# A state-space mixer and expert layer: units ordered by batch row, with weights split in rings and the outer stages placed inside the slots

## The edit

The three stages become one program of slots. Units run through all 8 groups of one row, then the next row, so that a row's sums over the groups stay in SBUF (`acc`) and need no scratch tensor. The weights no longer stay in SBUF: during the first row each tile is loaded raw, split, used and stored to DRAM in its split form (`store_wc`, `store_wo`), and in the other rows it is loaded split (`load_wc`, `load_wo`) into a ring of 6 tiles and one of 3 output pieces. Raw pieces pass through a ring of 4. The input steps of the next row and the expert steps of the row before are placed in single slots (`place`, `open_slot`); those of the first row come ahead of the first pair, those of the last row after the last. The transposed input of a row is written straight to `xT`, and not by way of DRAM.

The tiles and their order:

```diff
+NW, NO, NRAW = 6, 3, 4
...
+        brought = {k: [] for k in SLOTS}
+        for k in SLOTS:
+            keys = [("x", k + 3), ("g", k + 3)] if is_pair(k + 3) else []
+            if extra_of(k + 1):
+                keys.append(extra_of(k + 1))
+            brought[k] = [w_at[key] for key in keys]
...
         for k in SLOTS:
-            for g, j in tile_pieces[k]:
-                raw_at["t", g, j] = len(raw_at)
-            if k in out_piece:
-                raw_at["o", *out_piece[k]] = len(raw_at)
+            if 0 <= k + 1 < BS:
+                raw_at["o", k + 1] = len(raw_at)
+            for n in brought[k]:
+                if is_split(*w_by[n]):
+                    raw_at["t", n] = len(raw_at)
         raw_by = {n: key for key, n in raw_at.items()}
...
+        raw_slot = {raw_at["o", k + 1]: k for k in SLOTS if 0 <= k + 1 < BS}
+        raw_slot.update({raw_at["t", n]: k for k in SLOTS for n in brought[k] if is_split(*w_by[n])})
```

SyncE (`load_cum` and `load_ec` now hold the waits that stood ahead of their calls):

```diff
+                def load_raw(n):
+                    kind, i = raw_by[n]
+                    if n >= NRAW:
+                        old_kind, old = raw_by[n - NRAW]
                         if old_kind == "t":
-                            sp.wait_ge(wc_lo, CTILES * old_g + old_j + 1)
+                            sp.wait_ge(wc_lo, split_n[old])
                         else:
-                            sp.wait_ge(wo_lo, XC * old_g + old_j + 1)
+                            sp.wait_ge(wo_lo, old + 1)
+                    src = a["wo"][i, :, :] if kind == "o" else a["wc"][tile_of(*w_by[i]), :, :]
+                    sp.dma_start(raw[:, n % NRAW, :], src).then_inc(raw_in[n % NRAW], 16)
+
+                def store_wc(n):
+                    sp.wait_ge(wc_lo, split_n[n])
+                    sp.dma_start(dr["wc"][tile_of(*w_by[n]), :, :],
+                                 Wc[:, n % NW, :, :, :].rearrange("p l k c -> p (l k c)").bitcast(F32)
+                                 ).then_inc(wc_out[n % NW], 16)
...
+                def load_wo(q):
+                    piece = q % BS
+                    sp.wait_ge(wo_out[piece % NO], 16 * (piece // NO + 1))
+                    sp.wait_ge(o_mm, q - NO + 1)
+                    sp.wait_ge(wo_out[q % NO], 16 * len(range(q % NO, BS, NO)))
...
                 for k in SLOTS:
+                    if is_pair(k + 2) and k >= 1:
+                        if k + 2 >= BS:
+                            load_wo(k + 2)
+                    for n in raw_at.values():
+                        if n >= NRAW and raw_slot[n] == k + 1:
+                            load_raw(n)
+                    for n in brought[k - 1] if k - 1 in brought else []:
+                        if is_split(*w_by[n]):
+                            store_wc(n)
+                    if 0 <= k < BS:
+                        store_wo(k)
...
                     if k >= 0 and is_pair(k + 3):
-                        sp.wait_ge(intra, k + 1)
                         load_cum(k + 3)
                     if k >= 0 and is_pair(k + 1):
-                        sp.wait_ge(yi_ok, k + 1)
                         load_ec(k + 1)
...
+                    for n in brought[k + 1] if k + 1 in brought else []:
+                        if not is_split(*w_by[n]):
+                            load_wc(n)
```

VectorE's copy to the high part stands last in slot k, GpSimd's low part first in slot k+1:

```diff
-                    for piece in tile_pieces[k]:
-                        hi_c(*piece)
+                    for n in brought[k]:
+                        if is_split(*w_by[n]):
+                            hi_c(n)
...
-                    if k - 1 in tile_pieces:
-                        for piece in tile_pieces[k - 1]:
-                            lo_c(*piece)
+                    for n in brought[k - 1] if k - 1 in brought else []:
+                        if is_split(*w_by[n]):
+                            lo_c(n)
```

TensorE, the added steps of a slot (the other engines have theirs in the same slots or the next):

```diff
+                pe.wait_ge(consts, 5)
+                pe.wait_ge(par_in, 64)
+                pe.wait_ge(ffn_in, 64)
...
+                    if k in at["pd"]:
+                        dt_product(at["pd"][k])
+                    if k in at["x_norm"]:
+                        turn_x(at["x_norm"][k])
+                    if k in at["pr"]:
+                        sum_decay("pr", at["pr"][k])
+                    if k in at["pc"]:
+                        sum_decay("pc", at["pc"][k])
+                    if k in at["pq"]:
+                        turn_cum(at["pq"][k])
+                    if k in at["ff"]:
+                        expert(at["ff"][k])
+                    if k in at["fl"]:
+                        turn_low(at["fl"][k])
+                    if k in at["fr"]:
+                        route(at["fr"][k])
+                    if k in at["ft"]:
+                        turn_f(at["ft"][k])
```

More of the change, by code:

```diff
@@ L32, with layer @@
 SCALING = 32.0 / 16.0
+NR = E + ER
 NARR = 3
 DT, DL, NEG = range(NARR)
-def phase_inputs(nc, a, dr):
+NW, NO, NRAW = 6, 3, 4
+SOFT = 11
+def layer(nc, a, dr, out):
     with ExitStack() as ctx:
@@ L431, in phase_mixer @@
         eps_t = sb("eps_t", [P, CH])
+        junk = sb("junk", [P, 1])
+        wdt = sb("wdt", [P, KT, HEADS])
+        bias_b = sb("bias_b", [P, HEADS])
+        a_b = sb("a_b", [P, HEADS])
+        xnT = sb("xnT", [P, 2, KT, P])
+        i_stats = sb("i_stats", [P, CH, 6])
+        i_mv = sb("i_mv", [P, CH, 2])
+        i_rs = sb("i_rs", [P, CH])
+        z = sb("z", [P, SEQ])
+        e = sb("e", [P, SEQ])
+        va = sb("va", [P, SEQ])
+        vb = sb("vb", [P, SEQ])
+        vm = sb("vm", [P, SEQ])
+        base = sb("base", [P, KT, HID])
+        rl = sb("rl", [P, KT, NR])
+        lb = sb("lb", [ER, HID])
+        base_b = sb("base_b", [P, HID])
+        eidx = sb("eidx", [P, E])
+        f_stats = sb("f_stats", [P, CH, 3, 6])
+        f_mv = sb("f_mv", [P, CH, 3, 2])
+        f_rs = sb("f_rs", [P, CH, 3])
+        rout = sb("rout", [P, CH, NR])
+        top = sb("top", [P, CH, 8])
+        idx = sb("idx", [P, CH, 8], U32)
+        idxf = sb("idxf", [P, CH, 8])
+        gap = sb("gap", [P, CH, 1])
+        ex = sb("ex", [P, CH, 1])
+        wt = sb("wt", [P, CH, 3])
+        wf = sb("wf", [P, CH, 3, E])
+        lowT = sb("lowT", [ER, 2, P])
         pA = [pb("pA0"), pb("pA1")]
@@ L455, in phase_mixer, with sems @@
-        SLOTS = range(-5, NPAIR + 2)
+        def sems(n, name):
+            return [sem(f"{name}{i}") for i in range(n)]
+        wc_in, wc_out = sems(NW, "wc_in"), sems(NW, "wc_out")
+        wo_in, wo_out = sems(NO, "wo_in"), sems(NO, "wo_out")
+        raw_in = sems(NRAW, "raw_in")
+        cum_in = sems(3, "cum_in")
+        x_in, fx_in, f_out = sems(CH, "x_in"), sems(CH, "fx_in"), sems(CH, "f_out")
+        (par_in, ffn_in, ec_in, cum_out, ec_out, consts, item, tapped, tap, conved, silued, gated, turned, xdt_ok,
+         xw_ok, states, carried, state_ok, cdec_ok, relued, exped, s_ok, intra, inter, yi_ok, y_ok, y_sum, g_ok,
+         g_hi, g_lo, squared, ss_sum, ones_mm, ss_ok, r_step, r_ok, o_mm, acc_ok, score_mm, gm_ok, bt_mm, bt_ok,
+         wc_hi, wc_lo, wo_hi, wo_lo) = (
+            sem(n) for n in (
+                "par_in ffn_in ec_in cum_out ec_out consts item tapped tap conved silued gated turned xdt_ok "
+                "xw_ok states carried state_ok cdec_ok relued exped s_ok intra inter yi_ok y_ok y_sum g_ok "
+                "g_hi g_lo squared ss_sum ones_mm ss_ok r_step r_ok o_mm acc_ok score_mm gm_ok bt_mm bt_ok "
+                "wc_hi wc_lo wo_hi wo_lo").split())
@@ new lines, in layer @@
+        (i_stat, i_var, i_step, i_rstd, x_norm, x_hi, x_copy, x_lo, z_ok, soft, soft_e, soft_ln, a_exp, dt_ok, dl_ok,
+         cum_ok, neg_ok, cumT_ok, ecT_ok) = (
+            sem(n) for n in (
+                "i_stat i_var i_step i_rstd x_norm x_hi x_copy x_lo z_ok soft soft_e soft_ln a_exp dt_ok dl_ok "
+                "cum_ok neg_ok cumT_ok ecT_ok").split())
+        (f_stat, f_var, f_step, f_rstd, f_scaled, x1_ok, f_norm, f_xT, rout_ok, f_top, gap_ok, f_idx, idx_ok, ex_ok,
+         f_w, low_ok, lowT_ok, fo_ok, fo_scaled, f_done) = (
+            sem(n) for n in (
+                "f_stat f_var f_step f_rstd f_scaled x1_ok f_norm f_xT rout_ok f_top gap_ok f_idx idx_ok ex_ok "
+                "f_w low_ok lowT_ok fo_ok fo_scaled f_done").split())
@@ L457, in is_pair, with b_slot, c_slot @@
+        SLOTS = range(-20, NPAIR + 15)
         def is_pair(q):
             return 0 <= q < NPAIR
-        def extra_of(k):
-            u = k // XC + 1
-            if 0 <= u < UNITS and k % XC in (4, 5):
-                return ("b" if k % XC == 4 else "c"), u
-            return None
-        item_at, conv_at = {}, {}
+        def b_slot(u):
+            return XC * (u - 1) + 4 if u > 0 else -12
+        def c_slot(u):
+            return XC * (u - 1) + 5 if u > 0 else -11
+        extra = {}
@@ new lines, in layer, with open_slot @@
+        for u in range(UNITS):
+            extra[b_slot(u)] = ("b", u)
+            extra[c_slot(u)] = ("c", u)
+        def extra_of(k):
+            return extra.get(k)
+        BS = GROUPS * XC
```

(234 more changed lines are left out.)

1175 lines of the change are left out of this document (396 added, 779 removed).

## The program it belongs to

```python
x = x + layernorm(mixer(layernorm(x)))
x = x + layernorm(ffn(layernorm(x)))

def mixer(x):
    proj = x @ in_proj_w.T                       # gate | xBC | dt
    xBC = silu(causal_conv4(xBC) + conv_b)       # hs | B | C, B and C per group
    dt = softplus(dt + dt_bias); cum = cumsum(dt * -exp(A_log))
    y = ssd(hs, cum, B, C, dt) + D * hs          # scan over chunks, decay exp(cum_i - cum_j)
    g = y * silu(gate)
    g = g * rsqrt(mean_over_group(g * g) + eps) * norm_w
    return g @ out_w.T

def ffn(x):
    top-2 of x @ gate_w.T, softmax -> w_full     # [.., 8]
    return x @ base_w.T + base_b + 2.0 * sum_e w_full[e] * (x @ lora_A[e].T) @ lora_B[e]
```

## Baseline

| | |
|---|---|
| time, median of 3 runs (lowest to highest) | 3568.98 us (3563.57 to 3569.86) |
| the profiled execution's own time; its span | 3574.47 us; 3572.6 us |
| TensorE matmul busy | 3343.3 us, 94% |
| VectorE / ScalarE / GpSimd busy | 2353.4 (66%) / 2549.3 (71%) / 1749.2 (49%) us |
| moved by DMA | 408.83 MB, mean 114 GB/s |
| first projection of the mixer stage starts at | 139.64 us |
| idle time of TensorE ahead of L675, ended by VectorE's L943 | 47.0 us |
| TensorE's mean granted clock | 0.974 |

### Its profile

The page is one execution under the profiler, slowest core; times in us unless marked ns, Lnnn a source line. Parts: engine busy times, 40 slices in busy tenths (PEclk is TensorE's granted clock), DMA queues, the critical chain, the costliest instruction groups (busy, mean ns, idle before and its releaser), DMA issues. The chain is left out here.

```text
span 3572.6 us, 57206 instructions
## 1 busy us (share of the span) xinstructions
PE 3343.3 (94%) x19408; PEld 2724.6 (76%) x19408; DVE 2353.4 (66%) x4228; ACT 2549.3 (71%) x4692; POOL 1749.2 (49%) x1618
## 2 busy tenths in 40 slices
PE   3399999999999999999999999999999999999957
PEld 3278877888788887888788887888778887888834
DVE  8366676666766677666766677666766667666658
ACT  2277777777777777777777777777778777777711
POOL 1154465445644465444644465444654465444534
PEclk7699999999999999999999999999999999999979
DMA  4532243333432344323433344233433344332232
GB/s 146 162 111 85 96 135 126 106 103 107 138 113 99 113 141 136 103 98 113 133 116 108 106 138 139 99 107 106 132 123 109 110 136 130 104 104 83 77 113 74
DMA packets 218392, 408.83 MB, mean 114 GB/s; under 512 B 24704, under 2 KB 86400, under 8 KB 217984
## 3 DMA queue, kind: packets, MB, share of 16 engines
q1 hardware_dynamic: 218112, 405.26, 34.7%
HBM read 353.79 MB, written 51.38 MB: 113 GB/s over the span
## 5 line engine op out<-in xcount | busy, mean ns | idle before, releaser
L665 PE MATMUL pA<-xT,Wc 128*128 128x512 f32 x6912 | 1709.7, 398 | 47.5 <-DMA xT<-scratch_xt 31.5
L665 PEld LDWEIGHTS pA<-xT,Wc 128*128 128x128 f32 x6912 | 1276.6, 189 | 339.0 <-issue 40.1
L724 PE MATMUL pO<-Wo,gT 128*128 128x512 f32 x3072 | 786.3, 405 | 0.0
L922 DVE SCALAR_TENSOR_TENSOR conv<-pA,par,conv 128x511 f32<-128x511 f32 (+2 forms) x960 | 711.5, 747 | 34.4 <-ACT conv L790 5.5
L724 PEld LDWEIGHTS pO<-Wo,gT 128*128 128x128 f32 x3072 | 564.8, 191 | 118.5
L830 ACT ACTIVATE S<-S,tok 128x128 f32<-128x128 f32 x2048 | 627.4, 389 | 8.4
L1045 POOL TENSOR_TENSOR xw<-xdt,tok 128x384 f32<-128x384 f32 x256 | 215.4, 842 | 812.8 <-DVE xdt L969 812.8
L1069 POOL TENSOR_TENSOR gT<-y,gT 128x512 fp32r<-128x512 f32 x256 | 332.4, 1299 | 445.9 <-ACT gT L863 445.9
L808 ACT ACTIVATE hsT<-conv 128x512 f32<-128x512 f32 x256 | 162.0, 633 | 398.3 <-DVE conv L922 398.3
L790 ACT ACTIVATE conv<-pA,par 128x512 f32<-128x512 f32 x320 | 245.4, 767 | 186.0 <-PE pA L665 186.0
L1060 POOL TENSOR_TENSOR y<-y,yi 128x384 f32<-128x384 f32 x256 | 260.8, 1019 | 218.1 <-DVE yi L985 218.1
(11 more groups left out here) (145 smaller groups left out, 3469.4 us busy)
## 6 DMA issues: line engine op xcount, KB each, us to landing
S<-scratch_cum SPq DMA_DIRECT2D x256, 512.0 KB, 3.7
xT<-scratch_xt SPq DMA_DIRECT2D x128, 512.0 KB, 5.3
EC<-scratch_ec SPq DMA_DIRECT2D x512, 96.0 KB, 2.8
raw<-in_wc SPq DMA_DIRECT2D x144, 256.0 KB, 2.7
scratch_acc<-acc SPq DMA_DIRECT2D x128, 256.0 KB, 3.1
acc<-scratch_acc SPq DMA_DIRECT2D x112, 256.0 KB, 3.4
raw<-in_wo SPq DMA_DIRECT2D x64, 256.0 KB, 2.6
scratch_xt<-i_xhl SPq DMA_DIRECT2D x16, 512.0 KB, 3.7
```

The source lines that it names most:

```text
L665: mm = pe.matmul(pA[n % 2][:, :], Wc[:, wl, j, k, :], xT[:, u % 2, xl, k, :], start=(m == 0), stop=(m == 3 * KT - 1))
L724: mm = pe.matmul(pO[c][:, :], gT[:, gl, c * P:(c + 1) * P], Wo[:, wl, p, :], start=(p == 0 and m == 0), stop=(p == XC - 1 and m == 2))
L922: ins = dve.scalar_tensor_tensor(out=conv[:, t % 2, s:], in0=pA[n % 2][:, 0:SEQ - s], scalar=tap_of(kind, q, TAPS - 1 - s), in1=conv[:, t ...
```

## Timing with the edit

The changed kernel took 4243.8 us (median; 4239.9 to 4248.5) against 3566.3 us of the kernel before on the same chip: 1.19 times the time, 95% interval 1.188 to 1.192. The direction was as predicted. The time lies above the predicted range of 3720 to 4110 us.

What follows compares the result with a forecast made beforehand. The prediction took TensorE to bound the mixer, but a closed chain through SyncE, ScalarE and GpSimd to bound first-row slots: 3569 - 190 (ends) + 100 (moved matmuls) - 50 (splitting) + 525 (chain) = 3954 us, predicted 3950, range 3720 to 4110.

Steps and rivals of the forecast that it cites:

- the length of the chain: First row: each slot one closed chain through SyncE, ScalarE and GpSimd, about 21 us for 12.6, about +525 us over 64 slots.
- the other three rows: Slots behind the first row: +100 us for input and expert matmuls moved in, -50 us for splitting at group changes that vanishes.
- The moved matmuls: Three quarters of the input and expert matmuls move into slots, about +100 us with small gaps.
- The -50: Splitting no longer recurs for seven groups, whose slots cost about 50 us of idle TensorE: -50 us.
- The two ends: Input stage shrinks from 168 to about 85 us, expert stage from 160 to about 50: -190 us.
- The strongest way to a faster kernel: First row: GpSimd runs ahead, SyncE's loads land in time, only a microsecond a slot; about 3500 us; faster given 0.18.

## Looking back

### Why the direction was right and the size too small

**The main cause of the outcome is the place of one wait in SyncE's program.** The kernel works in slots, one for each pair of heads, and in each slot of the first row SyncE loads the raw weight pieces of the next slot first. Their ring has 4 places and a slot needs 3 or 4, so the load waits until earlier pieces are split, VectorE making the high part and GpSimd the low part; the last of these is a low part that GpSimd makes first thing in its next slot. The loads of running sums and decay stand behind that wait. ScalarE needs the sums in that same next slot, ahead of the steps that GpSimd's next split waits for. So each slot of the first row could only start when the one before had ended, a closed chain, at 23.4 us instead of 12.6: 683 us over 63 slots, against a whole loss of 678 us. With the two loads moved ahead of the raw pieces, and nothing else changed, the kernel took 3790.6 us instead of 4243.8. With the raw pieces waited for one slot later and the order kept, it took 3791.8. So two different ways to take the wait out of the chain give back 453 and 452 us. The prediction had this chain, link by link; its mechanism and direction were right, and two terms of its sum (3569 - 190 + 100 - 50 + 525 = 3954 us) were too small.

**The first term that failed is the length of the chain.** The prediction put its links at about 21 us a slot, and the first row at +525 us. Measured were 23.4 us and +683: 158 of the 290 us between its sum of 3954 us and the 4243.8 measured. In part this is addition. As it priced the links (1.3 + 1.7 + 8 + 3.1 to 4.2 + 2.3 + 1.5 + 1.3 + 2.6) they make 21.8 to 22.9, which would have given +589 to +659 us. The rest is size. In a plain slot of the trace, which took 23.1 us, SyncE waited for two low parts (2.7 us, where the prediction had one of 1.3), the issues up to the end of the sums' own took 3.7 us where it had 1.7, and the landing from there 5.5 us where it had 8: in all 11.8 us for 11.0. The remaining links took 11.3, within the 10.8 to 11.9 that it had. Slots in which a third tile is split are longer (the next one, with three low parts, took 24.4 us), and the mean is 23.4.

**The second term is the other three rows.** The prediction gave +100 us for the input and expert matmuls moved into slots and -50 us for the group changes that vanish, net +50. Measured were +176: another 126 of the 290 us. The moved matmuls take 95 us in these rows, so that term was right. The -50 was not. TensorE no longer waits at group changes, but it is idle 113 us of 2560 (4.4%) there, against 73 us of 3245 (2.3%) in the whole mixer before, group changes included. It waits 53 us for VectorE's taps, which now stand behind the inserted steps (in the slot at 1775 us they started 3.2 us after the first tap was there, behind a layer norm of the expert stage). Another 43 us come at the ends of units (of 8 slots), 23 times:

```profile
PE pA L545 <- issue: 43.3, 23, 3.5
...
1687.59 0.95 PE L620 MATMUL pA<-ones,ssq 128*128 128x1 f32 x8
1691.77 0.16 ACT L825 ACTIVATE ss<-pA 128x4 f32<-128x4 f32 x1
1692.03 4.40 PE L545 MATMUL pA<-xT,Wc 128*128 128x512 f32 x12 [3.49 <-issue]
```

All 23 of these waits stand right behind the sum of squares (L620). The change moved this step from before the scan products to right ahead of the next projection, which needs the same `pA` buffer; the buffer is free when ScalarE has read it (L825), and that read now stands behind a silu that waits for the taps. In the kernel before, ScalarE had read it 2.7 us before the projection came (at the unit end at 2009 us), and the projections of the whole mixer waited 5.3 us in all. No run put the step back alone. Last, the granted clock is 0.98 instead of 0.99 to 1.00: the projection matmuls take 255 ns each instead of 247, 41 us for the 5072 of them. About 20 us of these 41 come behind 11 of the 23 waits, where the twelve matmuls of a projection took 4.3 to 5.5 us instead of 3.0.

**The two ends were right.** One row's input stage instead of four and four expert tiles instead of sixteen were put at -190 us; the time outside the first and last output product fell by 195 us, from 366.7 to 171.4. The 11 us of the 290 that are left lie in the baseline: the two profiled executions are 665 us apart, the medians 678.

**The strongest way to a faster kernel did not happen.** It was that GpSimd runs far enough ahead for the loads to land in time, for about 3500 us. GpSimd's last steps of a slot wait for ScalarE (5.1 us in the plain slot), which waits for the sums (12.3 us there), so it can't run ahead. With the chain opened and the splits made one slot earlier the kernel took 3681.3 us, 3.2% over the kernel before: there the first row still takes 14.5 us a slot. That excess of 2 us a slot, 124 us in all, is not taken apart by a run, and its cause stays open. It goes with short waits of TensorE for VectorE (101 us), which is busy 737 of 910 us.

**That the first row moves 3 MB a slot was not the cause.** With the loads of the sums first and the splits one slot earlier the same bytes were moved at 228 GB/s instead of 142, and the sums landed no earlier behind their issue (median 7.3 and 7.2 us). Queueing counts only inside the closed chain: with the wait left in place and the stores moved behind the sums, the slot took 18.8 instead of 23.4 us and the kernel 3948.2 us. That GpSimd makes the low part right ahead of its use was not the main cause either: one slot of lead for the splits, with SyncE's order as it was, left the time at 4240.5 us. With the sums first the same lead brought the kernel from 3790.6 to 3681.3 us: the low part right ahead of its use costs 109 us, but only once the first chain is open.

The Trainium skill, in the page "DMA: Bandwidth & Descriptors", section "Anatomy of one DMA — SWDGE (gpsimd) path", says that the DMA engines do not wait on semaphores and any wait happens on the issuing sequencer before dispatch. The trace agrees in that SyncE's loads of the sums stand behind its wait: up to 17.2 us at a time on one raw piece.

### What to carry to other kernels

An engine that issues transfers runs its program in order, so each of its waits delays all loads behind it: for every wait ask which slot its event belongs to, and whether a load behind it feeds that same slot. If so, the slot is a closed chain, and its length is the sum of its links, not the busy time of the fullest engine; add the links up exactly, and expect every gain elsewhere to show only once the chain is open. Compare the places of a ring with the prefetch distance: 4 places with 3 or 4 pieces a slot, loaded a slot ahead, leave no place that was freed a slot ago (a larger ring was not run here). And when steps are moved within a slot, look at what frees the buffer that the next step needs: a read that stands late in another engine's order cost TensorE 43 us here.

### What the runs showed of the hardware

**An issue right behind stores takes longer.** In the kernel before, SyncE issued the load of the sums in 0.33 us (median). In the first row after, the same instruction right behind three or four stores of 512 KB took 1.18 us. With the stores behind it, it took 0.43 us. What stands ahead in the same slot isn't all: with the sums first in the slot the median was 0.32 us, and with the splits one slot earlier as well 1.17 us, where SyncE issued them right behind the stores of the slot before. That it is the stores still queued that slow the issue is an inference from these four.

```profile
L411 SPq DMA_DIRECT2D S<-scratch_cum x55: 744/1176/1842, 200.0 to 1491.2; - x55
...
DMA to landing us min/median/max: 5.0/7.2/8.0
```

In a chain that includes SyncE, an issue must be priced with what was issued just before it.

**VectorE's multiply takes twice as long beside GpSimd's split.** The 128x1024 multiply (L986), with both inputs in SBUF, takes 1.2 us alone and 2.3 us where GpSimd's low part (L1263) runs at the same time. In the kernel with the sums first and the splits earlier it has these lengths (ns, min/median/max), first in the first row, then in the others:

```profile
L986 DVE TENSOR_TENSOR S<-S,Gm x63: 1215/2311/2364, 91.3 to 992.4; 128x1024 f32<-128x1024 f32 x63
```

```profile
L986 DVE TENSOR_TENSOR S<-S,Gm x170: 1215/1220/2348, 1298.6 to 3590.3; 128x1024 f32<-128x1024 f32 x170
```

The copy to the high part (L937) varies as well, from 414 to 1531 ns: in this kernel two copies took 2.95 us beside GpSimd's steps L1297 and L1306, and 0.76 us in slots where they began ahead of L1297 or behind it. The Trainium skill, in "SBUF — State Buffer", section "SBUF: two separate sides", says that VectorE and GpSimd share one pair of ports, held for a whole instruction, and names VectorE operations with two SBUF inputs among those that need it. The trace agrees with that for the multiply, in that it is slow beside GpSimd's low part. A term for it belongs in the price of a slot that splits.

**The clock was lower while the chain was closed.** In the first row TensorE is busy 65% of the time and its mean granted clock is 0.82, between the levels of 1.2 and 2.4 GHz; the twelve matmuls of a projection take 4.6 to 5.5 us right behind an idle stretch of 8 to 14 us and 2.9 to 3.0 us later in the same slot. With the chain open and the splits earlier the clock is 0.97. TensorE's busy time was 3532 us against 3377 there. In the slot that begins at 145.9 us its projection ended at 152.6 us and ScalarE's first tap on it began at 161.4, behind the sums, so TensorE was no link of the chain there and the slower clock did not lengthen that slot.
